# One more sequence's scan in the scatter block of layer 2, one fewer beside its experts

**Trace summary.** The page is one execution under the profiler, slowest core; times in us unless marked ns, Lnnn a source line. Parts: engine busy times, 40 slices in busy tenths (PEclk is TensorE's granted clock), DMA queues, the critical chain, the costliest instruction groups (busy, mean ns, idle before and its releaser), DMA issues. The chain is left out here.

```text
span 2302.7 us, 44928 instructions
## 1 busy us (share of the span) xinstructions
PE 1905.7 (83%) x17548; PEld 986.7 (43%) x17548; DVE 1670.3 (73%) x2823; ACT 1220.7 (53%) x2473; POOL 505.8 (22%) x584
## 2 busy tenths in 40 slices
PE   2878877965628999989968799999698988787899
PEld 1222221533211337933333277767344345565554
DVE  5999999675889996579744755536576797776665
ACT  2999999232425884268744255555333021185433
POOL 1112110012874451134425500027200000001100
PEclk7898999987856999999988899999799999987999
DMA  8423420000632534534211112211123342000000
GB/s 272 83 56 86 81 56 1 1 18 17 174 128 39 128 54 129 165 62 72 27 21 51 57 57 79 67 45 54 47 89 106 124 115 73 9 1 27 1 19 19
DMA packets 151978, 156.06 MB, mean 68 GB/s; under 512 B 53212, under 2 KB 127770, under 8 KB 151762
## 3 DMA queue, kind: packets, MB, share of 16 engines
q1 hardware_dynamic: 142040, 137.18, 22.0%
q0 software_dynamic: 9728, 16.03, 3.0%
HBM read 87.46 MB, written 68.55 MB: 68 GB/s over the span
## 5 line engine op out<-in xcount | busy, mean ns | idle before, releaser
L434 ACT ACTIVATE a_E<-a_scores,a_nmax 128x512 f32<-128x512 f32 x512 | 343.2, 800 | 14.3 <-DVE a_nmax L367 13.6
L1008 ACT ACTIVATE a_E<-a_scores 128x512 f32<-128x512 f32 x512 | 273.7, 600 | 98.4 <-PE a_scores L1043 93.3
L367 DVE TENSOR_REDUCE a_nmax<-a_scores 128x2 f32<-128x1024 f32 x256 | 302.8, 1218 | 21.3 <-PE a_scores L449 17.5
L912 DVE TENSOR_REDUCE a_nmax<-a_first 128x2 f32<-128x1024 f32 x256 | 295.7, 1218 | 19.0 <-PE a_first L1033 17.8
L449 PE MATMUL a_scores<-a_Vh,a_Kh 48*128 48x512 bf16 x512 | 106.6, 414 | 100.0 <-ACT a_E L434 74.8
L1033 PE MATMUL a_first<-a_Kh,a_Qh 48*128 48x512 bf16 x512 | 149.3, 420 | 35.1 <-PEq L51 18.3
L462 PE MATMUL a_turn<-a_E,a_QS 128*32 128x256 f32 x2048 | 171.5, 411 | 2.2 <-DVE a_QS L377 1.8
L1043 PE MATMUL a_scores<-a_Qh,a_Kh 51*128 51x512 bf16 x512 | 162.7, 400 | 7.3 <-PEq L51 5.0
L1065 PE MATMUL a_out<-a_E,a_V 128*32 128x256 f32 x2048 | 163.0, 399 | 0.0
L434 ACT ACTIVATION_READ_ACCUMULATOR a_E<-a_scores,a_nmax 128x1 f32 x512 | 160.7, 321 | 0.0
L449 PEld LDWEIGHTS a_scores<-a_Vh,a_Kh 48*128 48x128 bf16 x512 | 24.9, 94 | 218.2 <-ACT a_E L434 177.3
(11 more groups left out here) (524 smaller groups left out, 4358.0 us busy)
## 6 DMA issues: line engine op xcount, KB each, us to landing
f_up<-in_L_up SPq DMA_DIRECT2D x32, 256.0 KB, 3.4
slots<-zeros SPq DMA_DIRECT2D x12, 640.0 KB, 6.4
a_Kh<-a_rows_k SPq DMA_DIRECT2D x16, 384.0 KB, 5.6
a_Vh<-a_rows_v SPq DMA_DIRECT2D x16, 384.0 KB, 10.0
a_Qh<-a_rows_q SPq DMA_DIRECT2D x32, 192.0 KB, 4.9
a_Kh<-a_rows_k SPq DMA_DIRECT2D x32, 192.0 KB, 5.3
f_xe<-slots SPq DMA_DIRECT2D x40, 128.0 KB, 2.0
outs<-f_ye SPq DMA_DIRECT2D x40, 128.0 KB, 1.7
```

The source lines that it names most:

```text
L367: v.tensor_reduce(nmax[:, rd % 2, r1, :, q], bank(b, u)[:], AX.X, ALU.max, negate=True).then_inc(S["max_ready"], 1)
L434: m = a.activation(E[:, u % NE, x], bank(b, u)[:, x], ACT.Exp, bias=nmax[:, rd % 2, r1, x, q:q + 1], accum_out=Z[:, rd % 2, r1, x, q:q + 1])
L912: v.tensor_reduce(out, slot_bank(n)[:], AX.X, ALU.max, negate=True).then_inc(S["slot_read"], 1)
L1008: a.activation(E[:, u % NE, x], ps_s[n % 3][:], ACT.Exp, scale=SCALE).then_inc(S["exp_ready"], 1)
```

**Old kernel.**

| | before |
|---|---|
| median of 3 runs | 2304.01 us |
| profiled execution, own time / span | 2304.65 / 2302.7 us |
| busy, whole span | PE 83%, DVE 73%, ACT 53%, POOL 22% |
| first and last scan of the scan block start | 1248.4 / 1307.4 us |
| first and last scan of the expert block start | 1322.0 / 1528.6 us |
| 1345 to 1355 us, in the expert block | PE 10.00 us busy, DVE 5.47, ACT 5.85, granted clock 1.00 |
| 1317 to 1326 us | granted clock 0.50 |

**Task.**

```python
def step(state, inp):
    qt, kt, vt, dt, gt = inp
    state = state * dt[..., None, None] + gt[..., None, None] * (kt[..., :, None] * vt[..., None, :])
    yt = jnp.einsum('bhd,bhde->bhe', qt, state)
    return (state, yt)
...
buf = jnp.zeros((E, capacity, C), dtype=xf.dtype).at[top_idx, rank_c].add(contrib)
h = jnp.einsum('ecd,edf->ecf', buf, c_fc)
h = jnp.square(jax.nn.relu(h))
expert_out = jnp.einsum('ecf,efd->ecd', h, c_proj)
gathered = expert_out[top_idx, rank_c]
```

**Patch.**

`FIRST_SCANS` goes from 3 to 4. `scan2` takes sequences 0 to 3 (32 tiles), `experts_and_scan2` sequences 4 to 7. Its number of expert tiles stays 40, so `ALL` is 32, and steps 32 to 39 have no tile of scan (`if s < ALL`); the addition of states behind the last step (`if ALL == TILES`) doesn't take place, and the sums of the fourth sequence of that block are made in step 32. Scatters stay two for each tile from the 19th on, 46 in all.

```diff
--- before.py
+++ after.py
@@ -2276,7 +2276,7 @@
                         gated(GATES[s])
 
 
-FIRST_SCANS = 3
+FIRST_SCANS = 4
 FIRST_SCATTERS = 18
```

**Predicted.** The prediction took VectorE to pace the scan block and TensorE the expert block. Its terms, 18.5 - 8.6 - 1.5 - 4 = +4.4 us on 2304.0, gave about 2308.5 us, range 2301 to 2314.

**Outcome.** About level: a run takes 0.29% more time than it did.

The changed kernel took 2314.67 us, median of 42 runs (2303.4 to 2321.9), beside 2304.99 us for the kernel before (42 runs). The ratio is 1.0029, 95% interval [1.0017, 1.0041]; on 2304 us that is +6.7 us, with an interval from +3.9 to +9.4. The ratio goes by the means, 2313.7 and 2307.1 us; the medians lie further apart, 9.7 us, since three executions of the kernel before took 2326.7 to 2331.5 us and lift its mean alone. The profiled execution took 2316.92 us, its span is 2314.8 us, 12.1 us more than that of before.

The account below looks back on a forecast made before the run.

Parts of the forecast that it names:

- the loss stays within 0.3%: Whole kernel: a small loss, about 2308.5 us on 2304.0; chance within 0.3% 0.63, slower by more 0.32, faster 0.05.
- The scan block: Scan block, paced by VectorE: eight extra tiles at 2.31 us each with nothing to hide, +18.5 us.
- The steps without a scan: Expert block, paced by TensorE: eight steps without the four spreads, each 1.07 us shorter, -8.6 us.
- The fifth addition of states: End of the expert block: one of five additions goes, 1.9 us of TensorE that hides some squares, taken as -1.5 us.
- The wait between the blocks: Between scan and expert block: TensorE's 6.08 us wait against 1.87 us elsewhere, read as scatters' completion, -4 us.

**Why the prediction held, and which terms were off.**

The prediction was a sum of four terms: eight more tiles in the scan block (+18.5 us), eight expert steps without their spreads (-8.6), one addition of states less (-1.5), and a wait between the blocks that the scatters cause and that would go (-4). That gave +4.4 us, 2308.5 us. Measured: a ratio of 1.0029, +6.7 us (interval +3.9 to +9.4), and layer 2 longer by 5.2 us between the two profiled executions. The direction and the mechanism held. The nearness of 5.2 to 4.4 is in part luck: the steps gave back 1.6 us more than forecast, while the scan block took 0.7 us more and 1.4 us came from a store that the prediction didn't have. And it is one pair of executions; two others with layer 2 as before the change make it +6.5 and +6.7 us.
By the ratio the changed kernel stands at 2310.7 us on the 2304.0 us that the prediction started from, inside its range of 2301 to 2314; the median of its own 42 runs, 2314.67 us, lies just above that range. The interval of the ratio reaches from 1.0017 to 1.0041, so whether the loss stays within 0.3% isn't settled.

**The main cause.** A tile of scan costs 2.31 us in the scan block and gives back only 1.27 us in the expert block. In the scan block VectorE's three passes over a tile run without a gap (in its last 42.5 us before the change VectorE was busy for 42.4), and the move adds nothing that could run beside them. In the expert block VectorE has slack (busy for 5.47 of 10 us, TensorE for 10.00), and the only thing that leaves TensorE's stream is the tile's four spreads. Eight tiles: +18.5 against -10.2 us. What softened the loss is a wait between the blocks that was not part of the scan at all: TensorE stood still for 3.06 to 6.08 us there in three executions with the old layer 2, and for 1.41 us after the change. With a fifth sequence moved, layer 2 grew by another 5.7 us at the same prices (2.31 and 3.74 us), with no wait left to gain.

**The scan block, predicted +18.5, measured +19.2 us.** The term was eight tiles at the pitch of two starts in the old trace, 2.31 us, and that pitch was read rightly. In the profiled pair the rest is the run-in: from 8.5 to 18.5 us behind the first scan the granted clock was 0.56, and 0.75 before the change; VectorE's idle time for the spreads was 6.2 us in the block instead of 5.8. That is no price of the move: the block as it was before took 59.0, 60.5 and 59.3 us in three executions, so the difference is 17.7 to 19.2 us.

**The steps without a scan, predicted -8.6, measured -10.2 us.** This term was mis-sized, and it is the largest error of the sum: it took 1.07 us a step, the distance from the first spread to the next up products, but the step went from 5.00 to 3.73 us, 1.27. The start of a group of matmuls in the timeline is not the end of the group before it. From the start of the down products to the next up products it was 2.95 us with the spreads (1400.05 to 1403.00) and 1.79 us without (1507.32 to 1509.11), so 1.16 us go there; the other 0.1 us goes between the up products and the transposes behind them, 1.83 us from start to start with the spreads and 1.73 without. The four spreads of 32 rows do overlap: they start within 0.02 us of each other and together cost 1.27 us, while one of them takes 1.1 us from its first record to the end of its second (1401.93 to 1403.05). The Trainium skill (TensorEngine Tiling (Array Packing), Key Properties) says that matmuls on different tiles of the array run in parallel, and that changing the tiling mode drains TensorE. The trace agrees with the first, and with the second in so far as the weight load of the up products starts 0.1 us ahead of them in steps without spreads (1507.73 and 1507.84, with a fifth sequence moved) and together with them behind spreads (1403.00); no run here took the drain alone.

**The fifth addition of states, predicted -1.5, measured -1.1 us.** The term was part of the 1.9 us that an addition takes on TensorE. The expert block, from its first scan to TensorE's start in the next, is 11.3 us shorter, of which the eight steps are 10.2, so 1.1 are left. The addition had covered a wait for ScalarE at the very end, which now shows as 0.82 us.

**The wait between the blocks, predicted -4, measured -4.7 us of TensorE's wait and -4.4 from scan to scan.** The reason given was the completion of the scatters, which the old trace only suggested by comparing two waits, 6.08 and 1.87 us. The reason was right, but the size rests on the longest of the waits: two more executions with the old layer 2 waited 3.06 and 4.11 us, so the change takes away 1.7 to 4.7 us of wait. That the profiled pair came so near to -4 is luck. Two runs show the reason from both sides. In the kernel before without its last 10 scatters, the wait fell to 1.41 us and the kernel took 0.9986 of its time (interval 0.9968 to 1.0003). In the changed kernel with the scatters held back until the last tiles, it rose to 8.29 us, ending 4.56 us behind the end of the last scatter's span, and the kernel took 1.0064 of the kernel before. The Trainium skill (Perfetto Trace Analysis, DMA Instruction — SWDGE (GPSIMD)) says that such an instruction ends in the profile when its descriptors are made, not when the data has moved; the traces fit that, in that TensorE went on only 4.56 us (four executions) or 5.49 us (one) behind the last end. Which part of the meeting waits for it, the clearing of semaphores or the barrier, was not tried.

**What the prediction left out.** GpSimd's first fetch of an expert output in the next block started 2.42 us behind TensorE's start instead of 1.04, as it waits for the last expert store to land; that is +1.4 us in layer 2. The store landed 3.1 us after its issue instead of 1.7. It did so in both traced kernels with four sequences in the scan block, and in none of the six with three or five (1.7 us each). So it goes with this change, though not with every moved sequence; why that store lands later was not tried.

**The 8.6 us of layer 3.** The profiled executions differ by 12.1 us, more than layer 2 explains. Layer 3's code is the same. Two stretches of it, each from the same instruction to the same instruction, first in the kernel before and then in the changed one (start and end, length, busy us of PE, PEld, DVE, ACT and POOL with counts, granted clock, DMA share, GB/s):

```profile
1865.30:1970.50 105.20, 92.44 (x2871) 58.71 (x2866) 85.39 (x144) 19.63 (x47) 0.00 (x0) 0.95 0.30 84
...
2106.10:2178.20 72.10, 62.24 (x243) 37.60 (x244) 46.68 (x117) 34.17 (x53) 13.36 (x16) 0.91 0.07 22
```

```profile
1867.70:1976.20 108.50, 93.96 (x2868) 59.13 (x2863) 85.39 (x144) 19.59 (x46) 0.00 (x0) 0.93 0.29 82
...
2114.40:2190.30 75.90, 66.27 (x243) 40.39 (x244) 46.61 (x117) 34.47 (x53) 13.25 (x16) 0.87 0.07 21
```

The work is the same (VectorE 46.68 and 46.61 us), but the second stretch takes 75.9 us at a clock of 0.87 instead of 72.1 at 0.91, and the first 108.5 instead of 105.2. These two are 7.1 of the 8.6 us. The other traces tell them apart. The second stretch took 75.6 to 76.0 us in five more kernels, three of them with three sequences in the scan block, and 72.0 us in one: the profiled execution of the kernel before had it short, and these 3.8 us aren't the change's. The first stretch took 101.8 to 106.8 us in the six kernels with three or five sequences, and 108.5 and 110.4 us in the two with four. The whole of layer 3, without the added delays, took 672.8 to 681.0 us in those six, and 685.8 and 689.2 us in those two. Two delays at the end of layer 2, of 5.4 and 10.9 us, made the kernel 5.5 and 8.8 us longer, so a later start alone doesn't explain that.
Layer 2's share, +5.2 to +6.7 us, lies inside the interval of the measured time, +3.9 to +9.4 us. But two traces are too few to say that the longer layer 3 is chance, and two times point the other way: by the medians the change costs 9.7 us, and the changed kernel with its scatters held back is +14.8 us (interval +10.1 to +19.6) for +10.5 us in layer 2. Whether a few microseconds of layer 3 belong to this change stays open.

**What to carry to other kernels.**

Before work is moved between two blocks, write for each the engine that sets its pace, and the moved work's price on that engine alone; a tile that takes the same busy time in both can cost nearly twice as much in one (2.31 us here) as it frees in the other (1.27 us). Take the price of work inside a TensorE-bound stream from the pitch of whole steps with and without it, not from the start of one group to the start of the next. Read a wait that you count on from more than one execution: the one here was 3.06, 4.11 and 6.08 us with the same code. Look at what is still in flight where a block ends: an indirect transfer issued in its last microseconds can cost several microseconds there that no engine shows as busy.

**What the runs showed of the hardware.**

- Between the scan block and the expert block, TensorE's wait was 1.39 or 1.41 us when the span of GpSimd's last scatter had ended more than 13 us before TensorE went on. Otherwise the wait was 3.06 to 8.29 us, and it ended 4.56 us (four executions) or 5.49 us (one) behind the end of that span.
- 6.28 us of useless VectorE work at the head of a block cost nothing that could be measured (ratio 0.9989, interval 0.9967 to 1.0011). That block begins with TensorE at the lower of its two rates (one spread's first record 1.22 us instead of 0.69). In the timeline the spreads ran ahead during the delay, and the block's end was set by the scatters, whose last span ended 97.5 us behind the indices with the delay and 96.7 to 97.1 us without.
- At the granted clock of 0.50 the expert block's first up products took 3.75 us before the change and 3.74 us after it, and at 1.00 up products took 2.00 us; the block meets this at its start in both kernels.
- The last of 40 expert stores landed 3.1 us after its issue in two traced kernels and 1.7 us in six others, each a store of 128 KB.
